# Full-attention heads: the values product issued one key tile later in two halves of 256 columns, the two maxima apart, the output copy in the next head

### What does this kernel compute?

```python
# x: 2 batches x 2048 tokens x 256, 16 heads of 16, float32
q = q.reshape(B, S, H, Dh)
...
scores = jnp.einsum('bqhd,bkhd->bhqk', q, k)
attn = jax.nn.softmax(scores, axis=-1)
out = jnp.einsum('bhqk,bkhd->bqhd', attn, v).reshape(B, S, D)
```

### What was edited?

`weighted` of a key tile is issued while the next tile is worked on (the last tile of a head in the next head's first). It is in two halves of 256 of each block's 512 columns, except for a head's first tile, which stays whole. The first half stands between the score products 0 and the first `far`, the second after the score products 1 and 2; the tile's second `far` follows that half, where both stood together before. ScalarE copies a head's output in the middle of the exponentials of the next head's second key tile. The loop over heads takes head 0 out by itself (`full_heads_loop_late`, on TensorE and ScalarE); GpSimd and VectorE keep their loops.

```diff
-                def weighted(i, q, kt):
-                    pe.wait_ge(p_ready, PC + i * NS + (kt + 1) * NQ)
-                    if kt == 0:
-                        pe.wait_ge(vh_ready, i + 1)
-                        pe.wait_ge(o_free, i + 1)
+                def weighted(i, q, kt, half):
+                    if half == 0:
+                        pe.wait_ge(p_ready, PC + i * NS + (kt + 1) * NQ)
+                        if kt == 0:
+                            pe.wait_ge(vh_ready, i + 1)
+                            pe.wait_ge(o_free, i + 1)
+                    if kt == 0 and half == 1:
+                        return
+                    lo, hi = (0, BLK) if kt == 0 else (half * (BLK // 2), (half + 1) * (BLK // 2))
                     for j in range(NQ):
-                        last = nc.tensor.matmul(k.psum[32 * j:32 * j + VP, 7, :], vh[:, q % 2, kt, :],
-                                                pT[:, kt % 4, j * BLK:(j + 1) * BLK],
+                        last = nc.tensor.matmul(k.psum[32 * j:32 * j + VP, 7, lo:hi], vh[:, q % 2, kt, :],
+                                                pT[:, kt % 4, j * BLK + lo:j * BLK + hi],
                                                 start=(kt == 0), stop=(kt == KT - 1), skip_group_check=True)
-                    last.then_inc(pv_done, 1)
+                    if kt == 0 or half == 1:
+                        last.then_inc(pv_done, 1)
...
-                def body(i, q, left):
+                def body(i, q, left, first=False):
                     ring = segment(q, left)
                     for kt in range(KT):
-                        score(i, q, kt, 3)
+                        former = (i, q, kt - 1) if kt > 0 else (i - 1, (q + 3) % 4, KT - 1)
                         after = (i, q, kt + 1) if kt + 1 < KT else (i + 1, (q + 1) % 4, 0)
                         more = kt + 1 < KT or left
+                        delayed = kt > 0 or not first
+                        maxima = ring[2 * kt:2 * kt + 2]
+                        score(i, q, kt, 3)
                         if more:
                             score(*after, 0)
-                        for ahead, h, p in ring[2 * kt:2 * kt + 2]:
+                        if delayed:
+                            weighted(*former, 0)
+                        for ahead, h, p in maxima[:1]:
                             far(i + ahead, h, p)
                         if more:
                             score(*after, 1)
                             score(*after, 2)
-                        weighted(i, q, kt)
+                        if delayed:
+                            weighted(*former, 1)
+                        for ahead, h, p in maxima[1:]:
+                            far(i + ahead, h, p)
                         if left and kt == ROW_KT:
                             row(i + 1, (q + 1) % 4)
...
(ScalarE)
-                        exps(i, q, kt, range(NQ))
+                        if kt == 1 and not first:
+                            exps(i, q, kt, (0, 1))
+                            out(i - 1, (q + 1) % 2)
+                            exps(i, q, kt, (2, 3))
+                        else:
+                            exps(i, q, kt, range(NQ))
...
                     if left:
                         exps(i + 1, (q + 1) % 4, 0, (0, 1, 2))
-                    out(i, q % 2)
```

More of the change, by code:

```diff
@@ L1516, in full_heads_loop, with full_heads_loop_late @@
         body(NH - 8 + x, x % 4, min(7 - x, 2))
+def full_heads_loop_late(eng, first, body):
+    first()
+    with eng.Fori(0, NH // 8 - 1) as it:
+        for x in range(1, 9):
+            body(it * 8 + x, x % 4, 2)
+    for x in range(1, 8):
+        body(NH - 8 + x, x % 4, min(7 - x, 2))
 def heads_full_stage(k, ctx, V, F):
@@ L1711, in body @@
                             score(*after, 2)
-                        weighted(i, q, kt)
+                        if delayed:
+                            weighted(*former, 1)
+                        for ahead, h, p in maxima[1:]:
+                            far(i + ahead, h, p)
                         if left and kt == ROW_KT:
                             row(i + 1, (q + 1) % 4)
-                full_heads_loop(pe, body)
+                full_heads_loop_late(pe, lambda: body(0, 0, 2, True), body)
+                for half in range(2):
+                    weighted(NH - 1, (NH - 1) % 4, KT - 1, half)
             @block.scalar
@@ L1753, in body @@
                         exps(i + 1, (q + 1) % 4, 0, (0, 1, 2))
-                    out(i, q % 2)
-                full_heads_loop(act, body)
+                full_heads_loop_late(act, lambda: body(0, 0, 2, True), body)
+                out(NH - 1, (NH - 1) % 2)
             @block.vector
```

### What does the profiler show before the change?

The page is one execution under the profiler, slowest core; times in us unless marked ns, Lnnn a source line. Parts: engine busy times, 40 slices in busy tenths (PEclk is TensorE's granted clock), DMA queues, the critical chain, the costliest instruction groups (busy, mean ns, idle before and its releaser), DMA issues. The chain is left out here.

```text
span 4391.3 us, 74529 instructions
## 1 busy us (share of the span) xinstructions
PE 3866.8 (88%) x23584; PEld 2207.0 (50%) x23584; DVE 2943.7 (67%) x5544; ACT 2287.0 (52%) x4361; POOL 821.5 (19%) x904
## 2 busy tenths in 40 slices
PE   7796689999999999995889796479999999996799
PEld 5685433333333333323778455346566566663455
DVE  7676688888888888836766536456666566662433
ACT  2353257777777777760245122135556566564322
POOL 5345200000000000001543414412212122120000
PEclk8898789999999999977999898779989899998799
DMA  5464713232323233103355204767666667652400
GB/s 88 98 200 154 197 17 49 33 49 33 48 33 48 38 44 45 22 6 110 37 168 174 76 18 127 197 180 191 181 172 183 167 183 188 176 145 65 128 26 29
DMA packets 217648, 452.77 MB, mean 103 GB/s; under 512 B 57018, under 2 KB 129722, under 8 KB 200506
## 3 DMA queue, kind: packets, MB, share of 16 engines
q1 hardware_dynamic: 180026, 358.80, 34.7%
q0 software_dynamic: 37248, 89.24, 7.5%
HBM read 272.59 MB, written 182.63 MB: 104 GB/s over the span
## 5 line engine op out<-in xcount | busy, mean ns | idle before, releaser
L1769 DVE TENSOR_REDUCE full_tops<-psum 128x1 f32<-128x1024 f32 x1024 | 1206.4, 1219 | 168.2 <-PE psum L1677 168.1
L1730 ACT ACTIVATE full_probs<-psum 128x512 f32<-128x512 f32 x2048 | 1066.1, 603 | 305.3 <-PE psum L1649 305.1
L2238 ACT ACTIVATE causal_probs<-psum 128x512 f32<-128x512 f32 (+3 forms) x1280 | 640.3, 533 | 404.7 <-PE psum L2110 232.7
L1649 PE MATMUL psum<-full_q,full_k 49*128 49x512 f32 x2048 | 658.5, 479 | 20.3 <-ACT full_probs L1730 13.7
L2289 DVE TENSOR_REDUCE causal_tops<-psum 128x1 f32<-128x1024 f32 (+7 forms) x704 | 586.9, 858 | 116.1 <-PE psum L2161 116.0
L1649 PEld LDWEIGHTS psum<-full_q,full_k 49*128 49x128 f32 x2048 | 287.3, 188 | 608.3 <-ACT full_probs L1730 571.4
L1658 PE MATMUL psum<-full_probs,full_vh 128*32 128x512 f32 x4096 | 562.0, 621 | 0.7 <-ACT full_probs L1730 0.7
L1677 PE MATMUL psum<-full_k,full_q 48*128 48x512 f32 x2048 | 402.7, 457 | 51.2 <-DVE full_negident L1762 23.5
L2110 PE MATMUL psum<-causal_q,causal_k 49*128 49x512 f32 (+3 forms) x1280 | 410.5, 454 | 12.5 <-ACT causal_probs L2238 8.3
L2161 PE MATMUL psum<-causal_k,causal_q 48*128 48x512 f32 (+4 forms) x1152 | 327.9, 416 | 68.9 <-DVE causal_tops L2304 32.6
L2140 PE MATMUL psum<-causal_probs,causal_vh 128*32 128x384 f32 (+3 forms) x3712 | 346.3, 436 | 1.2 <-ACT causal_probs L2238 1.2
(11 more groups left out here) (252 smaller groups left out, 5723.1 us busy)
## 6 DMA issues: line engine op xcount, KB each, us to landing
causal_bias<-bias_tiles SPq DMA_DIRECT2D x32, 1280.0 KB, 6.4
band_scores<-xn POOLq DMA_DIRECT2D x256, 160.0 KB, 4.4
moe_w_raw<-in_moe_w SPq DMA_DIRECT2D x44, 768.0 KB, 5.6
full_q<-qk_split SPq DMA_DIRECT2D x192, 128.0 KB, 5.6
full_k<-qk_split SPq DMA_DIRECT2D x192, 128.0 KB, 6.8
causal_q<-rot_parts SPq DMA_DIRECT2D x192, 128.0 KB, 5.3
causal_k<-rot_parts SPq DMA_DIRECT2D x192, 128.0 KB, 6.4
slot_outputs<-moe_y SPq DMA_DIRECT2D x42, 512.0 KB, 3.2
```

The lines of the kernel that those rows point to most:

```text
L1649: nc.tensor.matmul(k.psum[:, b, :], k_sb[at, q, kt * P:(kt + 1) * P], q_sb[at, q, n * BLK:(n + 1) * BLK], start=True, stop=True).then_inc( ...
L1730: nc.scalar.activation(pT[:, kt % 4, n * BLK:(n + 1) * BLK], k.psum[:, bank(q, u), :], ACT.Exp).then_inc(p_ready, 1)
L1769: nc.vector.reduce_max(mx[:, q % 2, u // 2, u % 2:u % 2 + 1], src, AX_X).then_inc(m_free, 1)
L2238: nc.scalar.activation(dst, k.psum[:, bank(q, u), 0:(hi - lo) * P], ACT.Exp).then_inc(p_ready, 1)
```

### How long did it take before?

| what | before |
|---|---|
| median of 3 runs | 4393.2 us (4388.37 to 4426.04) |
| the profiled execution's own time | 4392.84 us |
| its span in the trace | 4391.3 us |
| PE, DVE, ACT busy over the span | 88%, 67%, 52% |
| heads of the full attention, stretch from 582 to 1978 us: PE, DVE, ACT busy | 1363.87, 1162.34, 1080.68 us of 1396 |
| granted TensorE clock in that stretch | 0.97 of full speed |
| `weighted` (L1658), instructions | 4096 (8 per key tile, so 512 key tiles), mean 621 ns |
| maxima's reductions on DVE (L1769) | 1024, mean 1219 ns |
| exponentials on ACT (L1730) | 2048, mean 603 ns |
| output copies on ACT (L1740) | 32, median 586 ns; 9.0 us of waiting before 25 of them |

### What did the forecast say?

It took the order on TensorE, with the whole values product in the loop, to bound the kernel. 51 us from the tiles plus 5 from the output copy, 4393 less 56, gave 4337 us, range 4285 to 4390.

### Did it help?

Run time went down by 1.4%.

| what | before | after |
|---|---|---|
| median of 4 runs each | 4405.8 us (4388.37 to 4426.04) | 4352.7 us (4321.68 to 4409.38) |
| span of the profiled execution | 4391.3 us | 4352.4 us |
| ratio of the times, 95% interval | | 0.9856 (0.9816 to 0.9896) |
| one key tile in the steady heads | 2.61 us | 2.475 us |
| one head in the steady heads | 42.5 us | 41.05 us |

The account below looks back on a forecast made before the run.

Parts of the forecast that it names:

- The loop through the values product: TensorE order in full heads: the 0.99 us values product between score product 2 and the next pair closes the 2.61 us tile.
- Gives it an operand that has long been ready, and spreads the maxima so that DVE is fed: Values product and maxima in each tile: operand long ready, DVE fed every half tile; no separate size given.
- The price of a half: Values product on TensorE: eight 256-column matmuls hold it about 0.56 us, two such groups 1.12 against 0.99 whole.
- The size of the tile: Full heads: TensorE work 1.36 plus 1.12, 2.48 us, with 0.03 for waits 2.51; saves 0.10 over 512 tiles, 51 us.
- The output copy: Turn between heads: the 0.59 us copy stops waiting for the last product, the first product waits for it; 5 us saved.
- The way to the other side: Values halves: eight weight loads don't hide, half 0.75 us, tile 2.86, about 4520 us; slower by over 1% had chance 0.09.

### Why was the prediction right?

It said 4337 us, 56 us less, range 4285 to 4390, faster by over 1% with a chance of 0.60. Measured were 4352.7 us against 4405.8, ratio 0.9856 (0.9816 to 0.9896). The direction and the mechanism held. That the sum held as well is in part luck: terms that were off went opposite ways, and one of them, the last head, was not in it at all.

**The main cause.** TensorE works in the order written. Before, the whole values product, 0.99 us, stood between score product 2 and the next pair of score products, and a loop ran through it: 0.65 us from the start of an exponential until the bank it frees is taken by score product 2, 0.43 for that product, 0.99 for the values product, 0.54 until the next exponential starts, together the 2.61 us of a tile. (The prediction put the first at about 0.54; its sum did not use it.) TensorE's own starts add up to 2.35 of them (1.36 for the pairs, 0.99), and ScalarE idled 0.55. The change halves what stands between score products at either place. Each loop is then 0.44 + 0.65 + 0.43 + 0.57 + 0.34 = 2.43 us (an estimate from these terms as the runs show them), just less than TensorE's own work in the new order, twice 0.57 + 0.34 + 0.33, and the tile is that work, 2.475 us. With VectorE's reduction cut from 1224 to 692 ns each the tile stayed at 2.47 to 2.50 us, so it is TensorE's work and not VectorE's.

**The loop through the values product: right.** With only the delay of the change, the whole product left in its place, a tile took 2.61 us and the kernel 4418.3 us (ratio 1.0020, 0.9987 to 1.0052). With only the second maximum added behind that product, a tile took 2.85 us and the kernel 4528.1 us (1.0277).

**"Gives it an operand that has long been ready, and spreads the maxima so that DVE is fed": true, and worth nothing as such.** The two runs above have each of these alone. The delay is what makes it possible to put half of the product early; the spread matters since a second maximum in front of score product 1 is in a second loop. The prediction did not name that loop: score product 1, its exponential, the next score product 0, the half product, the maximum, score product 1. In the change it has room, if little (2.43 of 2.475 us). With both maxima in it the tile was 2.69 us and the kernel 4456.2 us (1.0095, 1.0050 to 1.0139); with the product whole in it 2.85 us and 4541.9 us (1.0278). So neither the halves nor the spread could be left out: each omission turned 63 us of gain into a loss of 42 or 123 us.

**The price of a half: right.** A group of eight halves was put at 0.56 us, from the 401 and 640 ns of the causal stage's shapes; it took 0.57, two of them 1.14 against 0.99 whole. How 0.56 follows from these durations is not said; in their proportion it would be 0.62 (0.99 x 401/640, an estimate) and the tile 2.60, no gain.

**The size of the tile: too small a gain.** TensorE's work was put at 2.48 us, which the trace shows; the 0.03 us allowed for waits never came. The tile saved 0.137 us, 512 tiles 70 us, where 51 were forecast.

**The output copy: wrong sign.** A gain of 5 us was counted. The head's first product now waits 0.33 us for the copy and then stands whole before score product 1; a turn from head to head costs 0.7 us more than before, 32 of them 22 us. With the delay and the copy moved, and nothing else, a head took 42.98 us against 42.52. Putting that product behind the score products instead gave 41.17 us a head against 41.05: the wait only moved, to the score products behind ScalarE's copy. How the 0.7 us divides between the copy and the whole product stays open.

**The last head: not foreseen.** Before, TensorE had gaps there (busy 13.19 of 16 us) and its granted clock fell from 1.00 to 0.5; a tile took 2.60 us at first and 4.07 after the fall. With the product in halves it is busy 29.45 of 30 us, the clock stays at 1.00, and a tile takes 2.18 us. From the last row of maxima to the last copy that is 70.5 against 43.5 us, 27 us of the gain, 19 of them by the clock. But it is one execution of each, and halves do not make the clock safe: with them and the head's first product moved behind the score products, the clock fell to 0.50 in the last head after a single wait of 0.67 us, and this stretch took 63.0 us. The 19 us are what this execution shows, not a sure part of the gain. The Trainium skill, "TensorE: Matmul & The Clock Gate", section "What's actually happening", says that the throttled state is the default and that activity releases it. The traces bear that out only in part: before the falls without halves TensorE was busy 81 to 85% of the time, and it was busy 98% where no fall came, but in the kernel just named it was busy in all of the 50 us from 1920 to 1970 and the clock stayed at 0.50.

**The way to the other side, exposed weight loads at 0.75 us a half: didn't happen.** A half took 0.57 us; its eight loads cover 0.16 us of TensorE's weight port, as eight of a whole product did.

Terms as they were in the profiled executions: for the 30 heads between the first and the last row of maxima 66 us for the tiles, less 22 at the turns; 27 for the last head: 71 us. Against that, 11 us for single heads that took longer and 21 us outside these heads leave 39 for this pair of executions; the ratio of the times gives 63.

### What carries over to other kernels?

On an engine that works in order, ask of each long operation which two waits it stands between, and add up the loop through it; a loop longer than the engine's own work can be shortened by splitting the operation, even if the pieces cost more (0.14 us more work a tile, 0.137 us less time). Check the second loop that the new place makes: the same product moved without the split cost 2.8%. And once the tile equals the engine's own starts, as here, no wait is left to remove: what can shorten it is less work on TensorE, or an order in which its starts lie closer together (a pair of products started 0.24 us after another pair in one order, 0.33 or 0.34 in this one; no run tries such an order with halves). Little is to be had: VectorE's two reductions would hold the tile at about 2.26 us (the estimate above).

### What did the runs show of the hardware that was not expected?

- **In the last head the clock fell although no gap there was long.** Before the fall TensorE waited 0.45 to 0.55 us once per tile (before 1912.19, say). It happened in each kernel with a whole product there: the kernel before and the one with the delay alone (busy 13.60 of 16 us, then 0.50), the whole product moved early (16.77 of 20 us, then 0.53) and the maxima moved apart alone (8.09 of 10 us, then 0.62 and 0.50). Of the four with halves it did not happen in three: the change, the one with both maxima together (1.00 from 2000 to 2030 us) and the one with half of the reduction left out. It did in the fourth, with the head's first product later, after one wait of 0.67 us. So the many short waits are not shown to be the cause, and each kernel has one trace.
- **One stall can cost far more than itself.** At a turn of the loop over heads TensorE of the kernel after stood still for 2.45 us (until 968.94, released by nothing that the trace shows); the clock then was 0.50 up to about 995 us, and that head took 54.95 us for 41.05. The kernel before has such a head too (50.09 for 42.5, a stall of 2.23 us until 926.26). By a count of the heads, both stalls stand where the loop of eight heads goes back to its start. In the other kernels' traces heads at such turns stand out too, by other amounts (62.69 us for 44.4 with both maxima together, 63.62 for 46.5 with the whole product early). This may be part of why times of one kernel differ by 1% and more; with one trace per kernel that is not shown.
- **A score product by itself costs more than in a pair.** Two products of 512 columns, on opposite halves of the array's rows, go by in 0.33 us; one that starts after a wait takes 0.43 until the next can start. The Trainium skill, "TensorE: Matmul & The Clock Gate", section "The mechanism", says that a weight load overlaps a running matmul only if it is for other rows. The trace agrees in so far as the two loads of a pair, on opposite halves, cover 0.19 us together (1202.79 in the kernel before), as long as one alone takes (0.18); that a load for the same rows has to wait no run here shows. The lone score product was the term that made most of the expectation for the whole product early too low, 0.21 of 0.28 us.
